# A pairwise bilinear kernel: its 32 tiles as a loop of four, four output slots for five, x two tiles ahead for three

**Profile.** The page is one execution under the profiler, slowest core; times in us unless marked ns, Lnnn a source line. Parts: engine busy times, 40 slices in busy tenths (PEclk is TensorE's granted clock), DMA queues, the critical chain, the costliest instruction groups (busy, mean ns, idle before and its releaser), DMA issues.

```text
span 768.5 us, 9248 instructions
## 1 busy us (share of the span) xinstructions
PE 630.3 (82%) x3392; PEld 398.1 (52%) x3392; DVE 581.0 (76%) x1152; ACT 174.3 (23%) x481; POOL 253.4 (33%) x358
## 2 busy tenths in 40 slices
PE   6999799888799696988788968699796889879750
PEld 3666466555465454665455545455554556546430
DVE  4999697768779586877778868689596887869760
ACT  2222222112222122221122212122121222212210
POOL 1444333224333233322333414243232333324330
PEclk9999999989989898999999989899898999989995
DMA  9999999999999999999999999999999999999992
GB/s 357 418 432 426 430 431 424 429 431 425 430 426 427 426 426 427 433 425 422 429 426 428 428 424 426 428 432 422 427 422 424 427 428 426 427 419 408 429 424 100
DMA packets 24957, 319.89 MB, mean 416 GB/s; under 512 B 2768, under 2 KB 2768, under 8 KB 8272
## 3 DMA queue, kind: packets, MB, share of 16 engines
q1 hardware_dynamic: 20736, 296.89, 91.1%
q10 hardware_dynamic: 4176, 22.42, 7.0%
HBM read 29.88 MB, written 289.41 MB: 415 GB/s over the span
## 4 chain that ended last, share of the span: by engine, by line
DMA 53%; PE 33%; POOL 6%; DVE 2%; ACT 1%; issue 1%; SPq 0%; POOLq 0%; ACTq 0%; DVEq 0%
DMA out_dram<-pool_sb 52%; PE unit L262 30%; POOL pool_sb L242 6%; PE unit L251 3%; DVE out_sb L337 2%; ACT pool_sb L218 1%; DMA x_sb<-x_dram 1%; SPq L161 0%; POOLq L103 0%; SPq L159 0%; ACTq L214 0%; DVEq L333 0%
## 5 line engine op out<-in xcount | busy, mean ns | idle before, releaser
L337 DVE TENSOR_TENSOR out_sb<-unit,x_sb 128x448 f32<-128x448 f32 (+3 forms) x1152 | 581.0, 579 | 160.8 <-PE unit L262 160.0
L262 PE MATMUL unit<-w_sb,xt_sb 64*128 64x448 f32 (+7 forms) x3008 | 573.3, 518 | 103.2 <-ACT pool_sb L218 102.9
L262 PEld LDWEIGHTS unit<-w_sb,xt_sb 64*128 64x128 f32 x3008 | 357.9, 199 | 262.8 <-ACT pool_sb L218 118.4
L242 POOL TENSOR_TENSOR pool_sb<-pool_sb,x_sb 128x256 f32<-128x256 f32 (+6 forms) x352 | 252.7, 741 | 490.2 <-ACT pool_sb L218 490.2
L218 ACT COPY pool_sb<-unit 128x256 f32<-128x256 f32 (+6 forms) x352 | 114.4, 385 | 444.4 <-PE unit L262 253.0
L194 ACT COPY xt_sb<-unit 128x384 f32<-128x384 f32 x128 | 61.5, 481 | 122.4 <-PE unit L251 122.4
L251 PEld LDWEIGHTS unit<-identity,x_sb 128*128 128x128 f32 x384 | 40.2, 142 | 80.0 <-DVE out_sb L337 67.0
L251 PE MATMUL unit<-identity,x_sb 128*128 128x128 f32 x384 | 70.2, 293 | 7.9 <-DMA x_sb<-x_dram 6.6
L194 ACT ACT_TABLE_LOAD x1 | 1.3, 1283 | 1.2 <-PEq L358 1.2
L229 POOL TENSOR_SCALAR_AFFINE_SELECT identity<-identity 128x128 f32<-128x128 f32 x1 | 0.3, 295 | 0.2 <-POOL identity L227 0.2
L227 POOL MEMSET identity<- 128x128 f32 x1 | 0.2, 205 | 0.3 <-POOLq L358 0.3
## 6 DMA issues: line engine op xcount, KB each, us to landing
out_dram<-out_sb SPq DMA_DIRECT2D x31, 2752.0 KB, 27.7
out_dram<-out_sb SPq DMA_DIRECT2D x31, 2400.0 KB, 26.6
out_dram<-out_sb SPq DMA_DIRECT2D x31, 2240.0 KB, 26.9
out_dram<-pool_sb SPq DMA_DIRECT2D x32, 1440.0 KB, 27.4
x_sb<-x_dram ACTq DMA_DIRECT2D x28, 768.0 KB, 12.4
x_sb<-x_dram SPq DMA_DIRECT2D x3, 768.0 KB, 14.1
out_dram<-out_sb SPq DMA_DIRECT2D x1, 1472.0 KB, 15.4
out_dram<-out_sb SPq DMA_DIRECT2D x1, 1440.0 KB, 13.6
```

The source lines that it names most:

```text
L242: nc.gpsimd.tensor_tensor(here, here, x_sb[buf][:, xj:xj + jn * E], ALU.mult).then_inc(pooled, 1)
L262: done = nc.tensor.matmul(unit_ps[s][:, h, 0:jn * E], xt_sb[buf][rows, m, :], w_sb[rows, col:col + jn * E], start=True, stop=True)
L337: nc.vector.tensor_tensor(out_sb[g % OUT_SLOTS][:, o:o + jn * E], unit_ps[s][:, h, 0:jn * E], x_sb[buf][:, xj:xj + jn * E], ALU.mult).then ...
```

**Old kernel.**

| | before |
|---|---|
| median of 3 runs | 770.41 us (770.36 to 770.68) |
| profiled execution, its own time | 770.59 us |
| span of the profiled execution | 768.5 us |
| mean granted TensorE clock | 0.923 |
| PE busy | 630.3 us (82%) |
| DVE busy | 581.0 us (76%) |
| POOL busy | 253.4 us (33%) |
| ACT busy | 174.3 us (23%) |
| bytes moved, mean rate | 319.89 MB, 416 GB/s |
| instructions | 9248 |

**Reference program.**

```python
# r_x: (4096, 24, 64) float32, L0_rec_W: (276, 64, 64) float32
i_idx, j_idx = _pair_idx(24)            # the 276 pairs i < j
xi = x[:, i_idx, :]
xj = x[:, j_idx, :]
return jnp.einsum('bpe,pef->bpf', xi, W) * xj      # (4096, 276, 64) float32
```

**Patch.** The program of each engine was written out for all 32 tiles. Now tiles 0 and 1 are written out, then a loop on each engine runs seven times over a body of four tiles (tiles 2 to 29), then tiles 30 and 31 are written out. In the loop, the tile number in addresses and in the counts that are waited for comes from the loop's register. OUT_SLOTS goes from 5 to 4, so that slots and buffers repeat every four tiles. The load of x for tile t+2 is issued at tile t, once tile t-2 is done, where before the load for tile t+3 was issued at tile t, once tile t-1 was done.

```diff
-    OUT_SLOTS = 5
+    OUT_SLOTS = 4
...
-        AHEAD_LOADS = X_BUFFERS - 1
-
-        def all_tiles(program):
-
-            for t in range(TILES):
-                program(t, t % X_BUFFERS, t // X_BUFFERS + 1, t == 0, TILES - 1 - t)
...
+        AHEAD_LOADS = 2
+        LOOP_TILES = 4
+        LOOP_FIRST = 2
+        ROUNDS = (TILES - AHEAD_LOADS - LOOP_FIRST) // LOOP_TILES
...
+        def all_tiles(eng, program):
+
+            for t in range(LOOP_FIRST):
+                program(t, t, 0, TILES - 1 - t)
+            with eng.Fori(0, ROUNDS) as c:
+                for t in range(LOOP_FIRST, LOOP_FIRST + LOOP_TILES):
+                    program(c * LOOP_TILES + t, t, c, AHEAD_LOADS)
+            for t in range(LOOP_FIRST + ROUNDS * LOOP_TILES, TILES):
+                program(t, t, 0, TILES - 1 - t)
+
+        def x_loads(t, rounds):
+
+            return (rounds * (LOOP_TILES // X_BUFFERS) + t // X_BUFFERS + 1) * 16
+
+        def stored_before(t, rounds, n):
+
+
+            g = t * len(CHUNKS) + n
+            doubles = 1 if g % OUT_SLOTS < len(CHUNKS) else 0
+            return (rounds * (LOOP_TILES * len(CHUNKS) // OUT_SLOTS) + g // OUT_SLOTS + doubles) * 16
+
+        def pool_stored_before(t, rounds):
+            return (rounds * (LOOP_TILES // POOL_SLOTS) + t // POOL_SLOTS) * 16
...
-                elif left >= AHEAD_LOADS:
-
-                    act.wait_ge(scaled, tile * SCALED)
-                    act.wait_ge(pooled, tile * POOLED)
-                    load_x(tile + AHEAD_LOADS, (buf + AHEAD_LOADS) % X_BUFFERS)
+                elif t + AHEAD_LOADS >= X_BUFFERS and left >= AHEAD_LOADS:
+
+                    act.wait_ge(scaled, (tile - 1) * SCALED)
+                    act.wait_ge(pooled, (tile - 1) * POOLED)
+                    load_x(tile + AHEAD_LOADS, t + AHEAD_LOADS)
...
-                        if g >= OUT_SLOTS:
-
-                            dve.wait_ge(stored[g % OUT_SLOTS], stored_before(g))
+                        slot = (t * len(CHUNKS) + c) % OUT_SLOTS
+                        if t * len(CHUNKS) + c >= OUT_SLOTS:
+
+                            dve.wait_ge(stored[slot], stored_before(t, rounds, c))
```

More of the change, by code:

```diff
@@ L3 @@
 from contextlib import ExitStack
+import itertools
 import numpy as np
@@ L139, in pairwise_bilinear @@
         block = ctx.enter_context(nc.Block())
-        AHEAD_LOADS = X_BUFFERS - 1
-        def all_tiles(program):
-            for t in range(TILES):
-                program(t, t % X_BUFFERS, t // X_BUFFERS + 1, t == 0, TILES - 1 - t)
[L148 to L154, removed]
+        AHEAD_LOADS = 2
+        LOOP_TILES = 4
+        LOOP_FIRST = 2
+        ROUNDS = (TILES - AHEAD_LOADS - LOOP_FIRST) // LOOP_TILES
+        assert LOOP_TILES % X_BUFFERS == LOOP_TILES * len(CHUNKS) % OUT_SLOTS == LOOP_TILES % POOL_SLOTS == 0
+        assert LOOP_FIRST * len(CHUNKS) >= OUT_SLOTS and LOOP_FIRST >= POOL_SLOTS
+        def all_tiles(eng, program):
[14 more added lines that the diff above has]
+            return (rounds * (LOOP_TILES // POOL_SLOTS) + t // POOL_SLOTS) * 16
         @block.sync
@@ L165, in _, with store @@
                 sp.dma_start(x_sb[t][:], x_tiles[t]).then_inc(x_loaded[t], 16)
-            def store(tile, buf, loads, first, left):
+            def store(tile, t, rounds, left):
                 for n, fields in enumerate(CHUNKS):
-                    slot = (tile * len(CHUNKS) + n) % OUT_SLOTS
-                    for i0, i1 in FIRST_CHUNKS[n] if first else [fields]:
+                    slot = (t * len(CHUNKS) + n) % OUT_SLOTS
+                    for i0, i1 in FIRST_CHUNKS[n] if t == 0 else [fields]:
                         last = max(u for u, (m, _) in enumerate(vector_units) if i0 <= 2 * m < i1)
@@ L177, in store, with load_x @@
                 sp.dma_start(out_tiles[tile, :, pair_cols(*POOL_CHUNK)],
[L178 to L184, removed]
+                             pool_sb[t % POOL_SLOTS][:]).then_inc(pool_stored[t % POOL_SLOTS], 16)
+            all_tiles(sp, store)
+            for t, n in itertools.product(range(TILES, TILES + LOOP_TILES), range(len(CHUNKS))):
+                g = t * len(CHUNKS) + n
+                if g < TILES * len(CHUNKS) + OUT_SLOTS:
+                    sp.wait_ge(stored[g % OUT_SLOTS], stored_before(t, 0, n))
+            for t in range(TILES, TILES + POOL_SLOTS):
+                sp.wait_ge(pool_stored[t % POOL_SLOTS], pool_stored_before(t, 0))
         @block.scalar
         def _(act):
-            def load_x(tile, buf):
+            def load_x(tile, t):
+                buf = t % X_BUFFERS
                 act.dma_start(x_sb[buf][:], x_tiles[tile]).then_inc(x_loaded[buf], 16)
@@ L195, in evacuate, with tile_program @@
                                unit_ps[s][:, 0, 0:(m1 - m0) * P]).then_inc(xt_ready, 1)
-            def tile_program(tile, buf, loads, first, left):
-                if first:
+            def tile_program(tile, t, rounds, left):
+                if t == 0:
                     cut = X0_FIELDS * E
@@ L211, in tile_program @@
                         act.wait_ge(pool_ready, tile * POOLS + k + 1)
-                        if k == 0 and tile >= POOL_SLOTS:
-                            act.wait_ge(pool_stored[tile % POOL_SLOTS], 16 * (tile // POOL_SLOTS))
+                        if k == 0 and t >= POOL_SLOTS:
+                            act.wait_ge(pool_stored[t % POOL_SLOTS], pool_stored_before(t, rounds))
                         for u, h, i, j0, jn in pool_pieces:
@@ L217, in tile_program @@
                                 o = (pairs(POOL_CHUNK[0], i) + j0) * E
-                                nc.scalar.copy(pool_sb[tile % POOL_SLOTS][:, o:o + jn * E],
+                                nc.scalar.copy(pool_sb[t % POOL_SLOTS][:, o:o + jn * E],
                                                unit_ps[s][:, h, 0:jn * E]).then_inc(staged, 1)
                     elif kind == "transpose" and left:
-                        evacuate(tile + 1, k, (buf + 1) % 2, s)
-            all_tiles(tile_program)
+                        evacuate(tile + 1, k, (t + 1) % 2, s)
+            all_tiles(act, tile_program)
         @block.gpsimd
@@ L230, in _, with tile_program @@
                                     pattern=[[-1, P]], channel_multiplier=1).then_inc(identity_ready, 1)
-            def tile_program(tile, buf, loads, first, left):
-                if first:
+            def tile_program(tile, t, rounds, left):
+                if t == 0:
                     pool.wait_ge(x_first, 16)
-                pool.wait_ge(x_loaded[buf], 16 * loads)
+                pool.wait_ge(x_loaded[t % X_BUFFERS], x_loads(t, rounds))
                 for n, (u, h, i, j0, jn) in enumerate(pool_pieces):
@@ L239, in tile_program @@
                     xj = (i + 1 + j0) * E
-                    here = pool_sb[tile % POOL_SLOTS][:, o:o + jn * E]
-                    nc.gpsimd.tensor_tensor(here, here, x_sb[buf][:, xj:xj + jn * E], ALU.mult).then_inc(pooled, 1)
-            all_tiles(tile_program)
+                    here = pool_sb[t % POOL_SLOTS][:, o:o + jn * E]
+                    nc.gpsimd.tensor_tensor(here, here, x_sb[t % X_BUFFERS][:, xj:xj + jn * E], ALU.mult).then_inc(pooled, 1)
+            all_tiles(pool, tile_program)
         @block.tensor
@@ L283, in tile_program @@
                     s = at % UNIT_BUFFERS
-                    if first and at == 1:
+                    if t == 0 and at == 1:
                         pe.wait_ge(x_loaded[0], 16)
@@ L289, in tile_program @@
                         continue
-                    if first and at < UNIT_BUFFERS:
+                    if t == 0 and at < UNIT_BUFFERS:
                         pe.wait_ge(xt_ready, at + 1 if at < 2 else TRANSPOSES)
@@ L303, in tile_program @@
                         if k == 0:
-                            pe.wait_ge(x_loaded[(buf + 1) % X_BUFFERS],
-                                       16 * (loads + (1 if buf == X_BUFFERS - 1 else 0)))
-                        transposes(k, (buf + 1) % X_BUFFERS, s)
+                            pe.wait_ge(x_loaded[(t + 1) % X_BUFFERS], x_loads(t + 1, rounds))
+                        transposes(k, (t + 1) % X_BUFFERS, s)
                         continue
                     unit = (vector_units if kind == "vector" else pool_units)[k]
-                    if first:
+                    if t == 0:
                         m, pieces = unit
@@ L314, in tile_program @@
                                 pe.wait_ge(w_loaded[n], 16)
-                    multiply(unit, s, buf % 2, vector_ready if kind == "vector" else pool_ready)
-            all_tiles(tile_program)
+                    multiply(unit, s, t % 2, vector_ready if kind == "vector" else pool_ready)
+            all_tiles(pe, tile_program)
         @block.vector
         def _(dve):
-            def tile_program(tile, buf, loads, first, left):
-                if first:
+            def tile_program(tile, t, rounds, left):
+                if t == 0:
```

(19 more changed lines are left out.)

**After the run.** The kernel now needs 0.66% more time.

The changed kernel takes 775.44 us (median of 4 runs, 775.33 to 775.64), the kernel before 770.38 us beside it: ratio 1.0066, 95% interval 1.0048 to 1.0083. It is 5.06 us slower, and the time lies 0.9 us above the range that was given.

What follows compares the result with a forecast made beforehand. The prediction took the transfers to bound the kernel for almost its whole span. Its terms summed close to 0 (perhaps 1 us less for instruction loads, 1 us more at the turns), giving 770.6 us, range 768.2 to 774.5.

Steps and rivals of the forecast that it cites:

- The transfers bound the kernel: Almost the whole span: DMA share 1.01 at 427 GB/s from 120 to 600 us, compute engines with time to spare.
- Only what lets the queues run dry can cost time: DMA queues: no byte that counts is removed, 319.89 MB stay, so only queues running dry could cost time.
- Four slots make VectorE wait some tenths of a microsecond: Second chunk of a tile: store needs 6.6 us, VectorE arrives after about 6; some 21 us of work stay queued behind.
- x two tiles ahead has time to land: Loads of x: about 24 us to land with the shorter lead, and 12.4 us taken.
- Register sums and turns stay hidden behind the slack: The loop: slack of 3.5 us per tile, 14 us per turn, behind 21 us of queued stores, hides few-microsecond stalls.
- The strongest way to slower, turns that stop the engines, with 777 us: Loop turns: several engines stop in succession beyond the slack, queue dry 1 us at each of seven turns; about 777 us.
- perhaps 1 us for the loop: Loop turns: the forecast's sum allowed perhaps 1 us more there.
- Perhaps 1 us less for instruction loads: DMA queues: instruction loads, together 0.2% of the queues, would fall and save perhaps 1 us.

**Why the prediction was wrong.**

The main cause: the end is set by one of the 16 DMA engines, which moves its packets back to back, and these packets get longer with the number of instructions that the engines execute, by about 2.1 ns for each one added. The loop, mostly by its register sums, raises the instructions from 9248 to 11589. With the loop written out, and four slots and the shorter lead of x kept, the kernel has 9249 instructions and took 770.40 us. With 2432 waits for a semaphore long at its value added to that, on GpSimd, it took 775.35 us. With 4864 of them in the loop it took 785.67 us. At the 2.04 and 2.10 ns of these two runs, 2341 instructions are 4.8 to 4.9 of the 5.06 us.

- *The transfers bound the kernel:* right, but the bound was read from the mean over 16 engines (a share of 1.01, 427 GB/s). The mean hides that one engine lags. At the end of the kernel before, the share is 0.07 for 13 us with no compute engine at work, and the last of the 16 parts of the last store, one for each DMA engine, lands 11.5 us after the fifteenth. The trace of the kernel before showed this; the path that sets the end is this engine's packets, tile after tile, and not the queues as a whole.
- *Only what lets the queues run dry can cost time:* this is the step that failed. The engine that sets the end did not run dry. It moves its packets back to back, and they get longer: 714 ns for 19200 bytes when the compute engines are done, 745 ns in the middle of the changed kernel. The other 15 engines seem to run dry at times (the rate from 360 to 600 us falls from 427 to 415 GB/s), but it is not they that set the end; the written-out kernel with four slots fell to 423 GB/s there and took 770.40 us.
- *Four slots make VectorE wait some tenths of a microsecond:* the place was right, the size was off. VectorE waits 100.7 us, 34 times, 3.0 us each. The sum itself was off: twelve pieces of 579 ns less four are 4.6 us and not about 6, which against 6.6 us for the store leaves a wait of 2.0 us. And a store is landed only when its last part is, and in the changed kernel that part is up to 12 us behind the fifteenth. The wait is off the path: the written-out kernel has 94.7 us of it and the time of before.
- *x two tiles ahead has time to land:* right, the loads take 12.1 us to land, 12.4 us in the kernel before, and the written-out kernel with this part of the change is no slower.
- *Register sums and turns stay hidden behind the slack:* right for the compute engines' own time, TensorE stands 88.6 us behind VectorE and still does not set the end. It was wrong to think that an instruction which delays no compute engine is free. The sum had perhaps 1 us for the loop; it was 5.0 us, from 770.40 us written out to 775.44 us.
- *The strongest way to slower, turns that stop the engines, with 777 us:* close in time and wrong in mechanism. At 2.04 to 2.10 ns an instruction, 0.1 to 0.3 us are left for all seven turns. A loop that goes round only once took 770.46 us, but there the register sums were gone as well, so no run prices a turn by itself. The trace speaks against the turns: the time that the changed kernel loses to the written-out one is spread over the four tiles of the body, 0.14 to 0.20 us each, and does not sit at the turn. The Trainium skill says in "Runtime: NRT & Kernel Launch", section "Instruction fetch mechanics", that a taken branch whose target lies outside the window that is held makes execution wait for a load of the target. The trace shows no such load from 130 to 700 us, so in that stretch the turns had none to wait for.
- *Perhaps 1 us less for instruction loads:* the loads did fall, from 45 packets to 14, and no gain from it is to be seen. The written-out kernel with 2432 spare waits has 64 of these packets and takes the changed kernel's time, 775.35 us.

What stays open is how an instruction reaches this one DMA engine. All times here are of executions whose instructions were recorded, so the recording itself may be what loads it, and no run shows what an instruction costs there when nothing is recorded. The price of 2.04 to 2.10 ns is measured for satisfied waits on GpSimd. That register sums cost alike is inferred: with the few instructions that the turns add, the loop's come to 2.2 ns each, if all 5.06 us are theirs. For other kinds of instruction nothing is measured.

**What to carry to other kernels.**

In a kernel bound by its transfers, look at the stretch after the last compute instruction: a DMA share near one sixteenth means that one engine sets the end, and then the mean share and the mean rate don't tell what the time depends on. Count added instructions as a possible cost of such a kernel, even on an idle engine (here 2.1 ns each, in recorded executions), and price a loop's register sums beside its turns. A new wait of 100 us is no proof of a cause; put back one part of the change and see whether the wait goes with the time.

**What the runs showed of the hardware.**

One of the 16 DMA engines is slower than the others while the compute engines run: in the kernel before it falls 11 us behind the fifteenth by tile 27, and stops falling behind when the compute engines are done (20.90 us for its last tile's stores, the fifteenth 20.95 us). The Trainium skill says in "DMA: Bandwidth & Descriptors", section "Latency and other measured facts", that two of the engines are usually slower and takes as its best guess the descriptor rings of DMAs that GpSimd issues. Here only SyncE and ScalarE issue DMAs, and still one engine lags; which of the 16 it is, the trace does not tell. Its time per tile follows the number of instructions: 23.55 us with 9249, 23.71 us with 11589 or 11681, 24.03 us with 16453. Each added wait cost 2.04 ns in a kernel without a loop and 2.10 ns in one with a loop.
